# Attention 0: maxima tiles seven steps ahead in place of nine, maximum rows two steps behind the last tile in place of three

## The edit

`lead` goes from 9 to 7 and `rows_off` from 3 to 2 for attention 0; attention 1 keeps its own numbers. By `ahead`, the lead of units 1, 2 and 3 is 3, 5 and 7 steps in both kernels; from unit 4 on it was 9 and is now 7. The tiles of a unit with full lead are one step apart, those of the others 0.75. The rows of a unit from 4 on were due at its start less 6 steps and are now due at its start less 5; those of units 1 to 3 keep their step. Work, instructions and buffers stay the same.

```diff
-    att0 = attention("att0", False, q0_t, k0_t, operands0, loads0, lambda pe: pe.wait_ge(s_vaug0, NT), split_f0, 9, 3, 3, 2, Head0)
+    att0 = attention("att0", False, q0_t, k0_t, operands0, loads0, lambda pe: pe.wait_ge(s_vaug0, NT), split_f0, 7, 3, 2, 2, Head0)
```

## What the kernel has to compute

```python
q = _split(lora_linear(x, Wq, bq, Bq, Aq))      # 1 x 16 x 1024 x 16
k = _split(lora_linear(x, Wk, bk, Bk, Ak))
v = _split(lora_linear(x, Wv, bv, Bv, Av))
scores = jnp.einsum('bhqd,bhkd->bhqk', q, k) * SCALE
attn = jax.nn.softmax(scores, axis=-1)
out = jnp.einsum('bhqk,bhkd->bhqd', attn, v)
...
x = x + _layernorm(_L0_attn_ref(_layernorm(x, axis=-1), ...), axis=-1)
```

## Baseline

| | before |
|---|---|
| time, median of 3 runs | 908.77 us (907.99 to 908.85) |
| profiled execution, its own time | 913.33 us |
| its span | 911.6 us |
| TensorE matmul busy | 849.7 us (93%) |
| VectorE busy | 584.2 us (64%) |
| ScalarE busy | 468.6 us (51%) |
| GpSimd busy | 361.6 us (40%) |
| maxima reductions L1051, both attentions | 246.3 us, 224 of them, idle before them 37.7 us |
| exponentials L1015, both attentions | 222.9 us, 448 of them |

### Profiler output for the unedited kernel

One profiled execution on the slowest core, in us unless ns is written; L12 is line 12 of the kernel. 1 busy time (PEld: TensorE's weight loads), 2 busy tenths in 40 slices (PEclk: granted clock), 3 DMA queues, 4 the chain that ended last, 5 costly groups with the idle time before them and its releaser, 6 DMA issues.

```text
span 911.6 us, 14136 instructions
## 1 busy us (share of the span) xinstructions
PE 849.7 (93%) x5208; PEld 554.9 (61%) x5208; DVE 584.2 (64%) x877; ACT 468.6 (51%) x911; POOL 361.6 (40%) x452
## 2 busy tenths in 40 slices
PE   7988999999889999998899999989999999999994
PEld 5643333333567677776744444367788888888883
DVE  5868999994376777766566777436445454454544
ACT  3356888888566546542135666755333333333323
POOL 4121214420024554434435355412446555655632
PEclk9989999999999999999859999999999999999997
DMA  8599230200002000000984100000431011010001
GB/s 244 120 194 183 51 89 5 72 1 3 1 1 96 1 1 0 1 1 18 219 161 110 41 3 2 2 2 1 177 125 68 3 70 69 1 70 1 1 0 47
DMA packets 22905, 51.37 MB, mean 56 GB/s; under 512 B 5516, under 2 KB 9804, under 8 KB 21556
## 3 DMA queue, kind: packets, MB, share of 16 engines
q0 software_dynamic: 10784, 30.49, 13.6%
q1 hardware_dynamic: 11908, 19.91, 7.7%
q10 hardware_dynamic: 144, 0.07, 0.0%
HBM read 39.47 MB, written 13.07 MB: 58 GB/s over the span
## 4 chain that ended last, share of the span: by engine, by line
PE 69%; DVE 16%; ACT 6%; issue 5%; POOL 2%; DMA 1%; SPq 0%; ACTq 0%; DVEq 0%; POOLq 0%
PE PS L589 39%; PE PS L970 10%; PE PS L952 9%; DVE mx L1051 6%; PE PS L921 5%; ACT pt L1015 2%; DVE stats L340 2%; DVE f_g L1462 1%; PE PS L940 1%; PE PS L926 1%; ACT g_hi L1370 1%; DMA wraw<-in_w_attn 1%; PE PS L933 1%; DVE x_res L396 1%; PE PS L1258 1%
## 5 line engine op out<-in xcount | busy, mean ns | idle before, releaser
L1051 DVE TENSOR_REDUCE mx<-PS 128x2 f32<-128x1024 f32 (+1 forms) x224 | 246.3, 1109 | 37.7 <-PE PS L921 17.2
L1015 ACT ACTIVATE pt<-PS 128x512 f32<-128x512 f32 x448 | 222.9, 550 | 87.0 <-PE PS L952 86.9
L1984 DVE TENSOR_TENSOR m_glo<-m_g,m_ghi 128x512 fp32r<-128x512 f32 x64 | 89.0, 1391 | 125.5 <-ACT m_ghi L1960 125.5
L970 PE MATMUL PS<-pt,vaug 128*32 128x256 f32 (+1 forms) x1664 | 141.5, 390 | 1.8 <-ACT o_t L1026 0.9
L2004 POOL TENSOR_TENSOR m_sw<-m_s,wb 128x512 f32<-128x512 f32 x64 | 82.8, 1294 | 132.4 <-ACT m_s L1815 111.3
L1815 ACT ACTIVATE m_s<-PS 128x512 f32<-128x512 f32 x64 | 38.1, 597 | 161.8 <-PE PS L589 161.8
L952 PE MATMUL PS<-q_t,k_t 64*128 64x512 f32 x448 | 108.6, 480 | 5.6 <-ACT pt L1015 4.7
L952 PEld LDWEIGHTS PS<-q_t,k_t 64*128 64x128 f32 x448 | 43.1, 187 | 99.4 <-ACT pt L1015 81.2
L921 PE MATMUL PS<-k_t,q_t 64*128 64x512 f32 (+1 forms) x448 | 94.7, 421 | 6.9 <-DVE mx L1051 6.5
L589 PE MATMUL PS<-xhi,w_hi 128*128 128x512 f32 x256 | 100.6, 393 | 0.1
L589 PE MATMUL PS<-xlo,w_hi 128*128 128x512 f32 x256 | 100.2, 392 | 0.0
(11 more groups left out here) (253 smaller groups left out, 1476.7 us busy)
## 6 DMA issues: line engine op xcount, KB each, us to landing
stage<-in_w_f POOLq DMA_DIRECT2D x7, 1536.0 KB, 7.1
q_t<-scr_q POOLq DMA_DIRECT2D x16, 256.0 KB, 4.9
wb<-scr_w SPq DMA_DIRECT2D x7, 512.0 KB, 7.3
k_t<-scr_k POOLq DMA_DIRECT2D x6, 512.0 KB, 6.1
stage<-in_w_f POOLq DMA_DIRECT2D x6, 512.0 KB, 3.9
scr_k<-parts SPq DMA_DIRECT2D x8, 256.0 KB, 3.4
scr_q<-parts SPq DMA_DIRECT2D x16, 128.0 KB, 2.6
q_t<-scr_q POOLq DMA_DIRECT2D x2, 1024.0 KB, 10.9
```

Source lines behind the costliest of these rows:

```text
L970: m = pe.matmul(PS[32 * j:32 * j + 32, 7, lo - 256 * half:256], vaug[:, kt, w:w + 32], pt[:, s % 4, par, lo:hi], start=kt == 0, stop=s + 1 ...
L1015: act.activation(pt[:, s % 4, par, q0:HALF], PS[:, 4 + (2 * s + par) % 3, q0:HALF], ACT.Exp, scale=0.25).then_inc(s_e, 1)
L1051: dve.tensor_reduce(mx[:, u % 4, qt:qt + 5:4, kh], PS[:, 2 * (n % 2):2 * (n % 2) + 2, 0:w], AX.X, ALU.max).then_inc(s_max, 1)
L1984: dve.tensor_tensor(m_glo[:, k % 3, :], m_g[:, k % 2, :], m_ghi[:, k % 3, :].bitcast(F32), ALU.subtract)\
```

## Measured

The kernel needs nearly the same time, 0.47% more.

| | before | after |
|---|---|---|
| median | 909.75 us (9 runs) | 913.84 us (9 runs) |
| profiled execution, its own time | 913.33 us | 911.76 us |
| its span | 911.6 us | 910.0 us |
| output 0 to output 1 | 13.20 us | 11.65 us |
| output 1 to output 13 (12 units) | 132.87 us | 136.74 us |

The ratio after to before is 1.0047, with an interval of 1.0029 to 1.0064: by the medians the change costs 4.1 us. The two profiled executions stand the other way round: the one of before had a granted clock of 0.83 from 35 to 60 us, that of after 0.93, and output 0 came at 74.03 us in place of 70.07. So the stretches are compared, not the spans. "Output k" is the reciprocal (L1036) that normalises unit k.

A forecast was written before the change was run, and what follows sets the result against it. With a maxima tile per step VectorE is as full as the step; behind the last tile, exponentials and their TensorE round trip hold it. Sum: 908.8 - 2.0 + 0.2 + 0.3, about 907.2 us, range 905.5 to 909.5.

The forecast's parts named there:

- Eight tiles in place of ten among the first full units: Attention 0, steps 11 to 18: two fewer maxima reductions save 2.0 us; two late steps becoming loaded give 0.16 us back.
- the clock of 0.84 in this stretch would stay: Steps 11 to 18, between outputs 0 and 1: granted clock stays 0.84, so 2.0 us is taken of up to 2.5.
- The gap on VectorE stays as it is and only moves to a later tile: Attention 0 units: about the same 0.53 us gap, ahead of a later tile; 0.3 us charged over some twelve units.
- The strongest way to the other side: Output, tile and rows in one step stall TensorE 0.3 us more in each of twelve units: +3.6 us, 910.7 us; slower 0.15.
- Four steps are enough for the maxima to land: Attention 0, maximum rows one step later against their unit: four steps, over 5 us, remain for the maxima to land.
- the starting point: Time of the kernel before, 908.8 us, from which the prediction's sum starts.

## Looking back

### Why the time rose, and where the prediction was wrong

The main cause: in each full unit of attention 0 the maximum rows now stand behind the output with a tile between, and VectorE idles twice where it idled once. A full unit takes 11.39 us in place of 11.02, and the eleven units from output 2 to output 13 took 125.35 us in place of 121.02, 4.3 us more. ("Output k" is the reciprocal that normalises unit k.) The shorter lead gives 2.0 us back, which is less.

**How the gaps arise.** Tiles, rows and outputs take two PSUM slots in turn, and TensorE writes an item only when the item two places before is done with. Between two tiles in a row this is double buffering: one is reduced while the other is written. Rows need no VectorE work, but take a slot. The tile behind the rows then uses the slot of the tile ahead of the rows, so its scores start only when that reduction ends, and VectorE waits for them: 0.60 us. Before, the order was tile, rows, output, tile. Rows and output stood side by side, and the wait for the slot fell once, on the output: 0.53 us. After, it is tile, output, tile, rows, tile. The output finds its slot free, but its transposes stand behind a score product in TensorE's order and end 0.2 us after the reduction ahead of them (161.42 and 161.22 us), which leaves 0.24 us; the tile behind the rows waits 0.60 us. VectorE's idle time in a unit went from 0.72 to 1.10 us at the same 10.29 us of work.

The kernel before has the costly order once itself, at output 1, where the rows of unit 3 fall behind output and tile of one step. Its trace shows the same gap there, first TensorE, then VectorE:

```profile
86.75 0.44 PE L940 MATMUL PS<-ident,o_t 128*128 128x128 f32 x2
87.37 0.50 PE L921 MATMUL PS<-k_t,q_t 64*128 64x512 f32 x2 [0.18 <-DVE mx L1051]
87.82 0.28 PE L933 MATMUL PS<-ident,nmp 128*16 128x128 f32 x1
...
89.20 0.50 PE L921 MATMUL PS<-k_t,q_t 64*128 64x512 f32 x2
...
89.74 4.97 DVE L1051 TENSOR_REDUCE mx<-PS 128x2 f32<-128x1024 f32 x4 [0.59 <-PE PS L921]
```

From output 1 to output 2 that kernel took 11.85 us at full clock, against 11.02 us in its later units. So the price of the new order could have been read before the change.

**What shows it.** With the old lead of nine and only the rows moved behind the output, the unit took 11.41 us, and the kernel 4.6 us more than before at equal clock (with the effect of the granted clock taken out by a fit over 89 runs), 4.3 us of it from output 2 to output 13. With the changed kernel's output put one step later, so that rows and output were neighbours again, the unit fell to 11.19 us with one gap of 0.53 us; the 0.17 us left against 11.02 us are not explained. With the rows put into the spare bank of the output's slot and the order of all instructions kept, the gap fell to 0.20 us, the unit to 11.02 us, and the kernel took 4.6 us less than the changed one at equal clock. The Trainium skill, on its page "PSUM — Partial Sum Buffer", in "PSUM bank collisions raise a hardware error", says to guard PSUM with semaphores by bank and quadrant and not by address. By that rule the rows may share the slot, since the output leaves its second bank unused; no run here shows a collision.

**The steps of the prediction.**

- *Eight tiles in place of ten among the first full units, worth 2.0 us, less 0.16 us at the end.* Right within what the runs can tell. With the rows behind the output in both, leads of nine and seven differ by 2.0 us at equal clock, uncertain by 1.2 us. In the traces of these two the stretch from output 0 to output 1 took 13.76 and 11.65 us; a lower clock in the first (0.88 against 1.00) has part in that. The last two units after the change took 0.1 us more. That the clock of 0.84 in this stretch would stay did not hold: it was 1.00 in the trace of the change.
- *The gap on VectorE stays as it is and only moves to a later tile; 0.3 us for all units.* This step failed. The gap did move, and at 0.60 us was about as long, but a second one of 0.24 us stayed ahead of the reciprocal. The term was 4.3 us, fourteen times the sum's figure. The prediction looked at the one step in which output, tile and rows meet, and took the waits around it as before.
- *The strongest way to the other side: output, tile and rows in one step stall TensorE, 0.3 us more in each of twelve units, 910.7 us.* The size nearly came, 0.375 us in each unit, but not for the meeting in one step: with the rows one step behind output and tile the unit still took 11.37 us. What costs is the slot. The prediction gave a slower kernel a chance of 0.15.
- *Four steps are enough for the maxima to land.* Right: from output 1 to output 13 the trace has no wait of the transposed scores on that DMA.

With the measured terms the sum is 2.0 saved, 0.1 and 4.3 lost: 2.4 us over before, beside 2.6 us at equal clock. The measured difference of medians, 4.1 us with an interval of 2.6 to 5.8 us (0.0029 and 0.0064 of 909.75), holds that only at its lower end. Of the other 1.5 us, 0.8 us go with the granted clock, whose mean was 0.9704 in the runs of the change and 0.9716 in those of before, by the fitted slope; the rest is unexplained. Whether the change lowers the clock, or chance did, stays open, and if it does, that part belongs to its cost. One pair shows how far the clock differs without a change in the work: the kernel before and the one with only the rows moved are alike up to the middle of unit 2, and had 0.83 and 1.00 from 35 to 60 us. Of the 6.6 us between the forecast of 907.2 us and the measured 913.84 us, 4.0 us are the failed step and 1.0 us the starting point, 908.8 us from three runs where nine gave 909.75 us.

### What to carry to other kernels

In a ring of two buffers, an item that the bottleneck engine does not work on breaks the double buffering of its neighbours. Put such items side by side, so that the exposed wait falls once, or give them no slot; here either gave a unit of 11.02 us in place of 11.39, 4.3 us in all, more than the 2.0 us that the shorter lead was worth. And when a change moves items in time, write down the new order in full and follow each slot through a whole period; an unchanged number of items says nothing about the waits. Look, too, whether the trace of before has the new order somewhere already.

### What the runs showed of the hardware

The granted clock had more weight in these times than the change. From 440 to 500 us, a stage that no experiment touched, it was 0.80 in both traces of before and in that of after, and 0.58 to 0.72 in those of the five altered kernels. In the runs of the kernel before the mean clock and the time went together, from 907.33 us at 0.976 to 920.09 us at 0.960.

```profile
440.00:500.00 60.00, 54.25 (x364) 28.14 (x363) 35.15 (x57) 21.95 (x57) 26.13 (x59) 0.80 0.77 174
```

With the rows late and the old lead:

```profile
440.00:500.00 60.00, 55.46 (x293) 28.31 (x292) 29.14 (x46) 17.18 (x44) 21.22 (x48) 0.60 0.73 163
```

TensorE was about as busy in both (54.25 and 55.46 us), and issued 364 matmuls in one and 293 in the other. Differences of one or two microseconds were read most surely in stretches of the trace at full clock.
